# 23 early and 4 late features, the last tile's pair stages split, TensorE's tiles in a new order

## The diff under test

The 17 gathered features are split: 13 of them, the dense feature and the nine small tables are the 23 early features, and the last four gathered are the late ones. The pairs are put in three chunks: two chunks with early pairs alone, a third with the rest of the early pairs and all that have a late feature; `W1` is ordered alike. For the last tile, `gram` makes the products of the early features alone, the first two chunks go through their turns and layer 1, and then the late features are turned and `gram_late` makes the products of all 27 features with the four late ones, in a bank of its own; the third chunk follows. The groups of gathered rows are now 4, 3, 3, 3 and 4 (in the last tile 2 and 2 at the end). Tile 1's Gram block starts ahead of tile 0's pairs and layers; the layers of tiles 1 and 2 stand behind their own Gram blocks, no longer behind the next tile's. Layer 2 walks its four input chunks once and feeds both halves from each. Two matmuls on zeros in tile 0 (`warm`) are gone. The copy that repeats the first columns of `z` moves from ScalarE to VectorE. ScalarE's list and `fills` follow TensorE's order; they are left out here, as are the lines that the new functions replace.

```diff
+    early, late = large[:-LATE], large[-LATE:]
+    return large, small, [0] + [n + 1 for n in early + small + late]
+
...
+def pair_chunks(F):
+    E = F - LATE
+    K = E // 2
+    cut = (E + 1) // 2
+    A = [(i, (i + k) % E) for i in range(cut) for k in range(1, K)]
+    B = [(i, (i + k) % E) for i in range(cut, E) for k in range(1, K)]
+    C = [(i, (i + K) % E) for i in range(E)]
+    C += [(i, E + l) for l in range(LATE) for i in range(E)]
+    C += [(E + i, E + i + k) for i in range(2) for k in (1, 2)] + [(E, E + 3), (E + 2, E + 3)]
+    return A, B, C
...
+    EARLY = NL - LATE
+    gather_slots = [*range(1, EARLY + 1), *range(E, F)]
+    groups = [range(1, 5), range(5, 8), range(8, 11), range(11, 14), range(E, F)]
+    last_groups = groups[:-1] + [range(E, E + 2), range(E + 2, F)]
...
+            def regroup_early(t):
                 dve.wait_ge(gram_ready, t + 1)
+                g = gram_ps[:].rearrange("p g j -> p j g")
                 if t >= 1:
+                    dve.wait_ge(pairs_ready, PAIR_PARTS * t)
                 nc.vector.transpose(z[:, 0:K, :], g[:, 0:K, :]).then_inc(z_ready, 1)
+                nc.vector.transpose(z[:, K:E, :], g[:, K:E, :]).then_inc(z_ready, 1)
+                if t < NT - 1:
+                    nc.vector.transpose(z[:, E + K:, :], g[:, E:F, :]).then_inc(z_ready, 1)
                 if t >= 1:
                     dve.wait_ge(bank_ready, fill_of["pairs", t - 1, ZC - 1] + 1)
+                dve.wait_ge(z_ready, Z_PARTS * t + 2)
+                nc.vector.tensor_copy(pairs[:, 0:chunks[0]].rearrange("b (i k) -> b i k", k=K - 1),
+                                      from_z(1, 0, [(33, HALF), (32, K - 1)])).then_inc(pairs_ready, 1)
+                nc.vector.tensor_copy(z[:, E:E + K, :], z[:, 0:K, :]).then_inc(z_repeated, 1)
+                dve.wait_ge(z_repeated, t + 1)
+                nc.vector.tensor_copy(pairs[:, first_pair[1]:first_pair[1] + chunks[1]].rearrange("b (i k) -> b i k", k=K - 1),
+                                      from_z(1 + HALF, HALF, [(33, E - HALF), (32, K - 1)])).then_inc(pairs_ready, 1)
+                nc.vector.tensor_copy(pairs[:, first_pair[2]:first_pair[2] + E], from_z(K, 0, [(33, E)])
+                                      ).then_inc(pairs_ready, 1)
+            def regroup_late(t):
+                if t == NT - 1:
+                    late = bank_ps[:, fill_of["late",] % RING, 0:32 * LATE].rearrange("p (g j) -> p j g", j=LATE)
+                    dve.wait_ge(bank_ready, fill_of["late",] + 1)
+                    nc.vector.transpose(z[:, E + K:, :], late).then_inc(z_ready, 1)
+                dve.wait_ge(z_ready, Z_PARTS * (t + 1))
+                base = first_pair[2] + E
+                nc.vector.tensor_copy(pairs[:, base:base + LATE * E].rearrange("b (l i) -> b l i", i=E),
+                                      from_z(E + K, 0, [(32, LATE), (1, E)])).then_inc(pairs_ready, 1)
+                base += LATE * E
+                nc.vector.tensor_copy(pairs[:, base:base + 4].rearrange("b (i k) -> b i k", k=2),
+                                      from_z(E + K + 1, E, [(33, 2), (32, 2)])).then_inc(pairs_ready, 1)
+                nc.vector.tensor_copy(pairs[:, base + 4:base + 6], from_z(E + K + 3, E, [(2, 2)])
+                                      ).then_inc(pairs_ready, 1)
...
+            def gram(t, low, high):
+                n = E if t == NT - 1 else F
+                if low == 0:
+                    last_group = fill_of["group", t, 3 if t == NT - 1 else 4]
+                    pe.wait_ge(bank_taken, taken(max(last_group, fill_of["table", NS - 1])))
+                    if t == 0:
+                        pe.wait_ge(gram_cleared, 1)
+                        pe.wait_ge(dense_spread, 1)
+                    else:
+                        pe.wait_ge(z_ready, Z_PARTS * t)
+                for g in range(low, high):
+                    for q in range(4):
+                        b = t * P + 32 * q + g
+                        v = T[:, b // 2, 0:n, b % 2]
+                        last = nc.tensor.matmul(gram_ps[32 * q:32 * q + n, g, 0:n], v, v, start=True, stop=True)
+                if high == 32:
+                    last.then_inc(gram_ready, 1)
+            def gram_late():
+                r = fill_of["late",]
+                t = NT - 1
+                pe.wait_ge(bank_taken, taken(fill_of["group", t, 5]))
                 for g in range(32):
                     for q in range(4):
                         b = t * P + 32 * q + g
+                        last = nc.tensor.matmul(bank_ps[32 * q:32 * q + F, r % RING, LATE * g:LATE * (g + 1)],
+                                                T[:, b // 2, :, b % 2], T[:, b // 2, E:F, b % 2], start=True, stop=True)
+                last.then_inc(bank_ready, 1)
...
-                if t == 0 and c < 2:
-                    nc.tensor.matmul(bank_ps[:, r % RING, :], warm[:, 0:P], warm[:], start=True, stop=True)
...
+            def layer1_pairs(t, c):
+                pe.wait_ge(bank_taken, taken(fill_of["pairs", t, c]))
+                for n in range(N1):
+                    last = nc.tensor.matmul(h1_sums(n), w1z[0:chunks[c], c, n * P:(n + 1) * P], zt[0:chunks[c], c, :],
+                                            start=False, stop=(c == ZC - 1), skip_group_check=True)
+                    if c == ZC - 1 and n % 2 == 1:
+                        last.then_inc(h1_done, 1)
+            def layer2(t):
+                pe.wait_ge(bank_taken, taken(fill_of["h2", t, N2 - 1] - RING))
                 for c in range(N1):
+                    pe.wait_ge(h1_relu, N1 * t + c + 1)
+                    for n in range(N2):
+                        last = nc.tensor.matmul(bank_ps[:, fill_of["h2", t, n] % RING, 0:P],
+                                                w2[:, c, n * P:(n + 1) * P], h1[:, c, :],
+                                                start=(c == 0), stop=(c == N1 - 1))
+                        if c == N1 - 1:
+                            last.then_inc(bank_ready, 1)
...
+            gram(0, 0, 32)
+            turn_group(1, 3)
+            turn_group(1, 4)
+            gram(1, 0, 16)
+            for c in range(ZC):
+                turn_pairs(0, c)
+            gram(1, 16, 32)
+            for c in range(ZC):
+                layer1_pairs(0, c)
+            turn_group(2, 0)
+            for c in range(ZC):
+                turn_pairs(1, c)
+            layer2(0)
+            turn_group(2, 1)
+            layer1_dense(1)
+            for c in range(ZC):
+                layer1_pairs(1, c)
+            layer3(0)
+            turn_group(2, 2)
+            layer2(1)
+            turn_group(2, 3)
+            turn_group(2, 4)
+            layer3(1)
+            gram(2, 0, 32)
+            turn_group(3, 0)
+            layer1_dense(2)
+            for c in range(ZC):
+                turn_pairs(2, c)
+            turn_group(3, 1)
+            for c in range(ZC):
+                layer1_pairs(2, c)
+            layer2(2)
+            turn_group(3, 2)
+            layer3(2)
+            layer1_dense(3)
+            turn_group(3, 3)
+            gram(3, 0, 32)
+            turn_pairs(3, 0)
+            turn_pairs(3, 1)
+            layer1_pairs(3, 0)
+            layer1_pairs(3, 1)
+            turn_group(3, 4)
+            turn_group(3, 5)
+            gram_late()
+            turn_pairs(3, 2)
+            layer1_pairs(3, 2)
+            layer2(3)
+            layer3(3)
```

More of the change, by code:

```diff
@@ L37 @@
 MOST_SMALL = 9
+LATE = 4
 ROWS_PER_PARTITION = 8
@@ L47, in slots_of @@
     large = [n for n in range(len(table_rows)) if n not in small]
-    return large, small, [0] + [n + 1 for n in large] + [n + 1 for n in small]
+    early, late = large[:-LATE], large[-LATE:]
[10 more added lines that the diff above has]
+    return A, B, C
 def pair_rows(features):
@@ L54, in pair_rows @@
     rows = []
-    for i in range(F):
-        for k in range(1, F // 2 + 1):
-            a, b = sorted((features[i], features[(i + k) % F]))
+    for chunk in pair_chunks(F):
+        for i, j in chunk:
+            a, b = sorted((features[i], features[j]))
             rows.append(a * F - a * (a + 1) // 2 + b - a - 1)
+    assert sorted(rows) == list(range(F * (F - 1) // 2))
     return rows
@@ L67, in dlrm_tower @@
     N1, N2 = H1 // P, H2 // P
-    K = F // 2
-    PAIRS = F * K
+    E = F - LATE
+    K = E // 2
+    PAIRS = F * (F - 1) // 2
+    chunks = [len(c) for c in pair_chunks(F)]
+    first_pair = [sum(chunks[:c]) for c in range(3)]
+    HALF = (E + 1) // 2
     large, small, _ = slots_of([t.shape[0] for t in tables])
@@ L74, in dlrm_tower @@
     Z_PARTS = 3
[L75 to L81, removed]
-    NG = len(groups)
[L89 to L116, removed]
@@ L117, in dlrm_tower, with groups_of @@
-    fills += [("h2", NT - 1, n) for n in range(N2)] + [("y", NT - 1)]
+    PAIR_PARTS = 6
+    assert LATE == 4 and E % 2 == 1 and F <= 32 and D == P and max(chunks) <= P
+    assert N1 == 4 and N2 == 2 and NL == 17 and NT == 4
```

(175 more changed lines are left out.)

54 lines of the change are left out of this document (16 added, 38 removed).

## The computation

```python
T = jnp.concatenate([dense[:, None, :], embs], axis=1)   # embs[:, f] = tbl_f[ids[:, f]]
Z = jnp.einsum('bnd,bmd->bnm', T, T)
iu0, iu1 = jnp.triu_indices(27, k=1)
h = jnp.concatenate([Z[:, iu0, iu1], dense], axis=1)
h = jnp.maximum(h @ W_top1 + b_top1, 0.0)
h = jnp.maximum(h @ W_top2 + b_top2, 0.0)
y = h @ W_top3
```

## Baseline

| | |
|---|---|
| time, median of 3 runs | 119.38 us (119.17 to 119.46) |
| the profiled execution: its own time, its span | 118.9 us, 117.1 us |
| TensorE matmul, weight load: busy | 90.3 us (77%), 73.3 us (63%) |
| VectorE, ScalarE, GpSimd: busy | 49.6, 47.3, 76.2 us |
| share of the chain that ended last | GpSimd 62%, issue 19%, TensorE 10%, DMA 4% |
| TensorE instructions | 1470 matmul, 1470 weight loads |

### One profiled run, no edit

The page is one execution under the profiler, slowest core; times in us unless marked ns, Lnnn a source line. Parts: engine busy times, 40 slices in busy tenths (PEclk is TensorE's granted clock), DMA queues, the critical chain, the costliest instruction groups (busy, mean ns, idle before and its releaser), DMA issues.

```text
span 117.1 us, 3397 instructions
## 1 busy us (share of the span) xinstructions
PE 90.3 (77%) x1470; PEld 73.3 (63%) x1470; DVE 49.6 (42%) x117; ACT 47.3 (40%) x87; POOL 76.2 (65%) x75
## 2 busy tenths in 40 slices
PE   5928999993918999999703089499949997957993
PEld 2306888872807868887502067399639996855890
DVE  4089899999475399300060000423007303004230
ACT  5027868996656479512041031035203412402212
POOL 3777877878877778777767767767767765000000
PEclk9996799999999999999995558999999999999999
DMA  1899999999999981111211222212212222000000
GB/s 47 217 254 276 256 254 257 262 246 250 256 246 266 242 235 35 43 46 50 71 46 46 66 49 55 64 50 55 62 46 66 52 50 62 6 6 6 0 0 1
DMA packets 6631, 13.46 MB, mean 115 GB/s; under 512 B 2132, under 2 KB 2644, under 8 KB 6617
## 3 DMA queue, kind: packets, MB, share of 16 engines
q1 hardware_dynamic: 4440, 8.80, 30.7%
q0 software_dynamic: 2176, 4.46, 14.7%
HBM read 13.25 MB, written 0.00 MB: 113 GB/s over the span
## 4 chain that ended last, share of the span: by engine, by line
POOL 62%; issue 19%; PE 10%; DMA 4%; DVE 1%; POOLq 1%; ACT 1%
POOL rows L248 62%; PE bank_ps L540 3%; PE h_ps L527 2%; DMA rows<-tbl,index 2%; PE gram_ps L492 2%; DMA index<-ids_pt 2%; POOLq L120 1%; PE bank_ps L549 1%; PE bank_ps L505 1%; PE bank_ps L476 1%; DVE z L409 1%; ACT h L302 0%; DVE z L410 0%; DVE pairs L425 0%; ACT y L308 0%
## 5 line engine op out<-in xcount | busy, mean ns | idle before, releaser
L248 POOL DMA_INDIRECT rows<-tbl,index x68 | 75.4, 1109 | 21.7 <-issue 20.4
L393 DVE TENSOR_SCALAR onehot<-ids_bc,row_id 125x512 fp32r<-125x512 int32 x63 | 25.8, 478 | 9.8 <-DMA ids_bc<-ids_small 3.9
L277 ACT ACTIVATE T<-bank_ps 128x512 f32<-128x512 f32 (+1 forms) x20 | 11.2, 568 | 32.4 <-PE bank_ps L476 32.3
L476 PE MATMUL bank_ps<-ident,rows 128*128 128x128 f32 x68 | 11.9, 297 | 15.3 <-DMA rows<-tbl,index 13.6
L459 PE MATMUL bank_ps<-onehot,hi 125*128 125x512 f32 x72 | 19.8, 420 | 2.7 <-DVE onehot L393 2.7
L409 DVE STREAM_TRANSPOSE z<-gram_ps 128x416 f32<-128x416 f32 x4 | 2.5, 616 | 41.2 <-PE gram_ps L492 41.2
L476 PEld LDWEIGHTS bank_ps<-ident,rows 128*128 128x128 f32 x68 | 8.3, 150 | 18.2 <-DMA rows<-tbl,index 15.9
L463 PE MATMUL bank_ps<-onehot,lo 125*128 125x512 f32 x72 | 18.4, 399 | 0.0
L459 PEld LDWEIGHTS bank_ps<-onehot,hi 125*128 125x128 f32 x72 | 13.5, 197 | 6.2 <-ACT hi L264 3.6
L492 PE MATMUL gram_ps<-T 128*27 128x27 f32 x1024 | 13.0, 197 | 5.3 <-issue 4.6
L463 PEld LDWEIGHTS bank_ps<-onehot,lo 125*128 125x128 f32 x72 | 14.1, 196 | 3.1
(11 more groups left out here) (32 smaller groups left out, 45.8 us busy)
## 6 DMA issues: line engine op xcount, KB each, us to landing
raw<-tbl SPq DMA_DIRECT2D x9, 448.0 KB
ids_bc<-ids_small SPq DMA_DIRECT2D x9, 256.0 KB, 8.4
rows<-tbl,index POOLq DMA_INDIRECT x68, 3.5
w1z<-W SPq DMA_DIRECT2D x1, 702.0 KB
w<-W SPq DMA_DIRECT2D x1, 512.0 KB
raw<-tbl SPq DMA_DIRECT2D x9, 52.0 KB
dense_sb<-dense_t SPq DMA_DIRECT2D x1, 256.0 KB, 8.3
w1d<-W SPq DMA_DIRECT2D x1, 256.0 KB
```

Source lines behind the costliest of these rows:

```text
L248: nc.gpsimd.indirect_dma_start(out=rows[:, t, s - 1, :], out_offset=None, in_=tables[n], in_offset=bass.IndirectOffsetOnAxis(ap=index[:, t ...
L277: nc.scalar.activation(slot_columns(t, slots), bank_ps[:, r % RING, 0:len(slots) * P].rearrange("d (s b e) -> d s b e", b=P // 2, e=2), AC ...
L393: nc.vector.tensor_scalar(onehot[0:n, j % 2, c, :], ids_bc[0:n, j, :], row_id[0:n, c:c + 1], None, ALU.is_equal).then_inc(onehot_ready, 1)
L476: last = nc.tensor.transpose(bank_ps[:, r % RING, i * P:(i + 1) * P], rows[:, t, s - 1, :], ident[:])
```

## Expected

Gathers, one issued every 1.24 us, then a serial chain through TensorE were taken to bound the kernel. Stages summed to a 119.3 us span, 2.2 longer, shaded to 1.4: 120.8 us forecast, range 118.4 to 122.4.

## Measured

Change in run time: +7.5%.

The changed kernel takes 128.42 us (median of 4, 127.9 to 130.06) where the kernel before takes 119.42: a ratio of 1.0747, with a 95% interval of 1.0701 to 1.0793. The profiled execution took 127.9 us, its span is 126.1.

The account below looks back on a forecast made before the run.

Parts of the forecast that it names:

- the sum: Last tile's stages added to the span's end: 119.3 us, 2.2 longer than before, shaded to 1.4 longer.
- The chain of late stages and the second stop: Last tile behind layer 1's first two thirds: late turns 1.2 us, late Gram block 4.7 with the same stop, to 112.1.
- The clock: Layers 1 and 2 of the last tile: priced from the kernel before's rows, with no term for TensorE's clock.
- The early start: Last tile's early Gram block: starts without the last four features at 97.3 us, 4.9 us sooner.
- The new order, layer 2's halves and the groups: Rest of the change: only layer 2's halves side by side got a saving, about 0.3 us.

## Review

### Why the prediction was wrong

The prediction said slower, because the late stages run one after the other behind the early ones, and the runs bear that out. But with 120.8 us and a range to 122.4 it was far too small: the change cost 9.0 us, and the sum had given 2.2, shaded to 1.4 for the chance that the late block's stop is shorter. Two steps failed. The sum has no term for TensorE's clock, whose fall cost about 3.4 us in the rows of layers 1 and 2; and it lets the early Gram block start 2.7 us sooner than it did. These are 6.1 of the 6.8 us by which the sum is short of the measured span.

The main cause of the loss is the split of the last tile. With it undone alone the kernel took 121.02 us (117.95 to 123.67), beside 119.95 for the kernel before on the same chip; with the split it took 128.42. With the dense part of layer 1 moved back behind the last tile's first Gram block in both, it took 119.52 us without the split and 126.4 with it. So the split costs about 7 us by the medians (7.4 and 6.9) and 8.3 to 10.0 by the lowest times, on chips that differ. In the traces the split starts the last tile's first Gram block 2.4 us sooner than the whole block and makes the stretch from that start to the end 26.1 us long instead of 16.7.

The sum was made of stages, and the trace of the changed kernel shows which held:

| stage of the last tile, us | predicted | measured |
|---|---|---|
| start of the early Gram block | 97.3 | 100.04 |
| early block, with its stop | 4.7 | 4.66 |
| first pair copies, turns, two thirds of layer 1 | 4.2 | 6.18 |
| turns and copies of the late features | 1.2 | 1.33 |
| late block, with a stop | 4.7 | 4.76 |
| late transpose, copies, turn | 1.6 | 1.80 |
| last third of layer 1 | 1.0 | 2.07 |
| from there to the end | 4.6 | 5.26 |
| sum: the span | 119.3 | 126.1 |

- **The chain of late stages and the second stop: right.** A stop is time in which TensorE waits for nothing that the profile shows. The late block moves 4 columns per matmul where the early one moves 23, and costs as much as a whole Gram block, 4.76 us, because its 256 passes are as many and it stops for 1.96 us as the early one does for 2.15. With half of its matmuls left out it took 1.24 us with no stop, and the kernel 124.87. The stops lie about 128 passes apart or a multiple of it (253, 128, 250, 378 and 254 recorded passes), and 128 passes are 256 instructions with their weight loads; the queue that carries instructions moved 13 packets and 0.21 MB, 16 KB each, and each of the six stops that TensorE makes from 55 us on ends 2.3 to 2.7 us after one of these packets. That the stops are waits for code is inferred from this and not shown; the profile names no releaser.
- **The clock: the first step that failed.** The prediction took layer 1's and layer 2's rows at the durations of the kernel before, in which the granted clock is 1.00 from the last Gram block on, and has no term for the clock. The new order took away what stood behind that block: layer 3 of tile 2 and the dense part of layer 1, rows of 0.49 and 1.16 us that filled the wait for VectorE. Now TensorE stops for 2.15 us, works 0.73 and waits 1.59, and the clock falls to 0.50; in the late block's stop it falls to 0.50 again. Layer 1's 16 passes take 3.74 us for 1.96 at a clock of 1.00, its last 8 2.07 for 1.16, layer 2 2.71 for 2.02: 3.4 us together, priced by rows of kernels in which the clock held. With the dense part put back behind the early block alone the clock held there (1.00 from 104 to 112 us), the 16 passes took 1.96 us again and the kernel took 126.4; with nine matmuls on zeros about the late block's stop as well, its lowest time was 122.43, against 118.04 for the kernel before on that chip. What makes the clock fall is shown only in part: in that last run it fell behind the early block, after a stop of 2.61 us, although the dense part stood there, and with half of the late block left out it fell behind that block without a stop, in a wait of 0.93 us. In the kernel after it fell in the 1.59 us wait and was back at 1.00 by 112 us, ahead of the late block and behind layer 1's 16 passes and the turns.
- **The early start: the second step, mis-sized.** 4.9 us were expected and 2.19 came. The prediction let the start follow the gathers, 96.6 us, with 0.7 for TensorE's other work. The last gather that this block needs was issued at 92.49 us, and gathers of that stretch land 2.5 us after their issue (median), near 95.0; the turn of its rows, the last ahead of the block, starts only at 98.96 and shows no wait for rows. TensorE worked from 88.8 to 99.4 us on the layers of tile 2 and on turns, as these now stand ahead of the block in its list, and the clock had fallen behind tile 2's block too (0.50 from 89 to 91 us; its dense part took 1.90 us where one ahead of it took 1.06). With the dense part moved back the start came 1.26 us sooner, counted from tile 2's Gram block.
- **The new order, layer 2's halves and the groups** got only 0.3 us in the sum. With the split undone and the dense part moved back the kernel took 119.52 us, the kernel before beside it 121.15, with ranges that overlap: no loss, and a gain is not shown.

So the 9.0 us are, to within 0.1, 7.9 of late stages in series and 3.4 of clock, less 2.2 of earlier start. The 7.9 hold some clock too: in the run with the dense part moved back and the nine matmuls on zeros, in which the clock was 1.00 from 106 us on, the same stretch took 7.2. What the clock would do if the early block had no stop either stays open.

### What to carry to other kernels

Work that is brought forward on a serial tail pays only by the time that its start moves; before splitting, put beside it every stage that the second part runs through again, with its fixed costs: here 7.9 us of turn, Gram block, transpose and copy for 2.2 us of start. Read from TensorE's own list, and not from the gathers alone, when the first part can start. When filler work is moved out of a wait on TensorE, look at what the clock did there before (here 1.00, and 0.50 with the filler gone), and cost the rows behind at both clocks. Here many short matmuls were priced by their number of instructions and the stops in them, not by their columns: 4.76 us with 4 columns each, 4.66 with 23.

### What the runs showed of the hardware

The stops that "issue" ends can be read as one grid over TensorE's whole list: those of the kernel after lie 253, 128, 250, 378 and 254 recorded passes apart, close to multiples of 128. The early and the late block each cross two such points and stop at the second, for 1.95 to 2.61 us where no matmuls on zeros stood in them. Fewer columns per matmul (4 for 23) didn't shorten that.

The last tile's Gram block of 256 passes took much the same at either clock: 4.69 us with a stop of 2.15 in the kernel before (granted clock 1.00), 4.80 us with a stop of 1.31 at 0.50, in the kernel with the split undone and the dense part moved back. The slower passes came out of the stop: they took 3.50 us together for 2.55. In the other runs such a block took 4.46 to 5.23 us where no matmuls on zeros stood in it.

The clock's answer to a stop was not the same in each execution: with the dense part behind the early block it stayed at 1.00 after a stop of 1.95 us and fell to half after one of 2.61 us (0.50 from 102.4 us). It also fell where the late block had no stop, in a wait of 0.93 us behind 128 passes (0.50 from 113.8 us).
